# First attention: reciprocals of the softmax repeated over partitions by two DMAs, the values' products moved half a group back, values in a ring of three

## The diff under test

1. The reciprocals of a pair of heads take another way to all partitions: VectorE inverts them, transposes them in blocks of 32x32, one DMA writes them to DRAM by rows, and a second one, issued once the first has landed, reads them back repeated over 64 partitions for each head, into one of two buffers `spread`. `widen`, the transposes of `spread_rinv` on TensorE and the copy `take_spread` on ScalarE are gone; `take_pv` waits for the second DMA.
2. `pv(i, 0)`, which stood in group `i` after `turn_qk`, stands at the start of group `i + 1`; `pv(i, 1)`, which stood there, stands after `score(i + 1, 2, 0)`, in the middle of it. `take_pv` moves with them. Nothing takes the place of `pv(i, 0)` between `turn_qk(i + 1, n)` and `turn(i, 3, 0)`. In the last group `pv(7, 0)` comes after the last `turn`.
3. The values go from the bank straight into a ring of three buffers; GpSimd's `place_v` is gone.
4. The DMAs of weights on the SyncE queue are interleaved with the new ones. The maxima are kept in the order of the tiles, without `STAT_AT`. The layer norms count in semaphores that all four stages share.

```diff
-            v_next = tmp("v_next", [P, TT, DH])
-            v = tmp("v", [P, TT, DH])
+            V_RING = 3
+            v = tmp("v", [P, V_RING, TT, DH])
             q_t = tmp("q_t", [P, HEADS, T], F32R)
             k_t = [tmp(f"k_t{n}", [P, T], F32R) for n in range(2)]
             probs = tmp("probs", [P, 2, PROBS])
             probs_t = tmp("probs_t", [P, HEADS, PROBS])
             nmax = tmp("nmax", [P, 2, TT])
             rowsum = tmp("rowsum", [P, HEADS, TT])
-            rinv = tmp("rinv", [P, HEADS, TT])
-            wide_rinv = tmp("wide_rinv", [P, TT, 2, DH])
-            spread = tmp("spread", [P, T])
+            rinv = tmp("rinv", [P, 2, 32])
+            rinv_t = tmp("rinv_t", [P, 2, 32])
+            spread = tmp("spread", [P, 2, T])
+            by_row = [nc.dram_tensor(f"a0_by_row{n}", (32, TT, 32), F32, kind="Internal").ap() for n in range(2)]
...
+                def spread_rinv(i, n):
+                    sp.wait_ge(rinv_turned, i * 2 + n + 1)
+                    after(sp, spread_in[n], 16 * i)
+                    sp.dma_start(by_row[n].rearrange("c t j -> t c j"), rinv_t[:, n, :]).then_inc(row_out[n], 16)
+                    sp.wait_ge(row_out[n], 16 * (i + 1))
+                    after(sp, o_ready, (i - 1) * 2 + n + 1)
+                    sp.dma_start(spread[:, n, :], by_row[n][0:2 * TT].rearrange("(h s) t j -> h (s t j)", h=2).rearrange(
+                        "h (o f) -> h o f", o=1).to_broadcast([2, DH, T])).then_inc(spread_in[n], 16)
...
-                for g in range(RAW + 2, G0):
-                    load_group(g)
-                    if g > RAW + 2:
-                        load_ug(g - RAW - 1)
-                for c in range(G0 - RAW - 1, UG_STEPS):
-                    load_ug(c)
+                for i in range(G0):
+                    spread_rinv(i, 0)
+                    if RAW + 2 + i < G0:
+                        load_group(RAW + 2 + i)
+                    spread_rinv(i, 1)
+                    if i and i + 1 < UG_STEPS:
+                        load_ug(i + 1)
...
-                def spread_rinv(i, n):
-
-                    pe.wait_ge(widened, i * 2 + n + 1)
-                    after(pe, o_ready, i * 2 + n)
-                    for t in range(TT):
-                        mm = pe.transpose(pv_bank[:, t * P:(t + 1) * P], wide_rinv[:, STAT_AT[t]].rearrange("p h r -> p (h r)"), ident[:])
-                    mm.then_inc(spread_out, 1)
-
                 def pv(i, n):
                     for c in range(CHUNKS):
                         pe.wait_ge(taken[c], i * HEADS + 2 * n + 2)
-                    pe.wait_ge(v_ready, i * TT + TT)
-                    pe.wait_ge(spread_ready, i * 2 + n + 1)
+                    pe.wait_ge(v_read, i * TT + TT)
+                    after(pe, o_ready, i * 2 + n)
                     for kt in range(TT):
                         for h in (2 * n, 2 * n + 1):
                             at = (h % 2) * DH
-                            mm = pe.matmul(pv_bank[at:at + DH, kt * P:T], v[:, kt, :],
+                            mm = pe.matmul(pv_bank[at:at + DH, kt * P:T], v[:, i % V_RING, kt, :],
                                            probs_t[:, h, TURN_AT[kt]:TURN_AT[kt] + (TT - kt) * P],
                                            start=(kt == 0), stop=(kt == TT - 1))
                     mm.then_inc(pv_done, 1)
...
                     if i:
-                        pv(i - 1, 1)
+                        pv(i - 1, 0)
                     score(i, 1, 2)
                     beside(0)
...
                     beside(2)
                     score(i, 2, 0)
+                    if i:
+                        pv(i - 1, 1)
                     turn(i, 1, 1)
...
                     turn(i, 2, 1)
-                    spread_rinv(i, 0)
                     turn(i, 2, 2)
                     if i < LAST:
                         for n in range(3):
                             turn_qk(i + 1, n)
-                    pv(i, 0)
                     if i == LAST:
                         put_out(1, 0, EARLY)
                     turn(i, 3, 0)
                     if i < LAST:
                         score(i + 1, 0, 2)
                     turn(i, 3, 1)
-                    if i < LAST:
-                        spread_rinv(i, 1)
                     turn(i, 3, 2)
                     if i < LAST:
                         score(i + 1, 0, 0)
                         score(i + 1, 0, 1)
-                spread_rinv(LAST, 1)
+                pv(LAST, 0)
                 put_out(2, 0, EARLY)
                 pv(LAST, 1)
                 put_out(3, 0, OUT_CHUNKS // 4)
...
-                def take_spread(i, n):
-                    act.wait_ge(spread_out, i * 2 + n + 1)
-                    act.copy(spread[:], pv_bank[:]).then_inc(spread_ready, 1)
...
-                    take_spread(i, 0)
                     if i < LAST:
                         round_qk(i + 1, 0)
                         round_qk(i + 1, 1)
...
                     if i < LAST:
-                        take_spread(i, 1)
                         exp(i + 1, 0, 2)
                 round_ug(LAST)
-                take_spread(LAST, 1)
...
-                    after(dve, v_ready, (i - 1) * TT + t + 1)
+                    after(dve, pv_done, (i - V_RING + 1) * 2)
...
-                        dve.tensor_copy(v_next[:, t, :], project_bank(i, t)[:, QK_COLS:COLS]).then_inc(v_read, 1)
+                        dve.tensor_copy(v[:, i % V_RING, t, :], project_bank(i, t)[:, QK_COLS:COLS]).then_inc(v_read, 1)
...
-                    dve.reciprocal(rinv[:, pair, :], rowsum[:, pair, :]).then_inc(inverted, 1)
+                    dve.reciprocal(rinv[:, n, 0:2 * TT].rearrange("p (h s) -> p h s", h=2), rowsum[:, pair, :]).then_inc(inverted, 1)
+
+                def turn_rinv(i, n):
+
+                    dve.wait_ge(inverted, i * 2 + n + 1)
+                    after(dve, row_out[n], 16 * i)
+                    dve.transpose(rinv_t[:, n, :], rinv[:, n, :]).then_inc(rinv_turned, 1)
...
                 def take_pv(i, n):
                     dve.wait_ge(pv_done, i * 2 + n + 1)
-                    dve.tensor_tensor(o_t[:, i * 2 + n, :], pv_bank[:], spread[:], ALU.mult).then_inc(o_ready, 1)
+                    dve.wait_ge(spread_in[n], 16 * (i + 1))
+                    dve.tensor_tensor(o_t[:, i * 2 + n, :], pv_bank[:], spread[:, n, :], ALU.mult).then_inc(o_ready, 1)
...
                     maxima(i, 1, 0)
+                    if i:
+                        take_pv(i - 1, 0)
                     take_turned(i, 0)
                     if i < LAST:
                         take_qk(i + 1, 1)
@@ -688,26 +694,28 @@
                     invert(i, 0)
                     if i < LAST:
                         take_qk(i + 1, 2)
+                    turn_rinv(i, 0)
                     maxima(i, 2, 0)
                     maxima(i, 3, 2)
                     if i < LAST:
                         take_qk(i + 1, 3)
+                    take_turned(i, 1)
+                    maxima(i, 3, 1)
                     if i:
                         take_pv(i - 1, 1)
-                    take_turned(i, 1)
-                    maxima(i, 3, 1)
                     take_turned(i, 2)
                     maxima(i, 3, 0)
                     if i < LAST:
                         rest_qk(i + 1, 0)
                         rest_qk(i + 1, 1)
                     invert(i, 1)
-                    take_pv(i, 0)
+                    turn_rinv(i, 1)
                     if i < LAST:
                         maxima(i + 1, 0, 2)
                     take_turned(i, 3)
                     if i < LAST:
                         maxima(i + 1, 0, 0)
+                take_pv(LAST, 0)
                 take_pv(LAST, 1)
...
-                def widen(i, n):
-
-                    pool.wait_ge(inverted, i * 2 + n + 1)
-                    after(pool, spread_out, i * 2 + n)
-                    pair = rinv[:, 2 * n:2 * n + 2, :]
-                    by_tile = wide_rinv[:].rearrange("p s h r -> p h s r")
-                    pool.tensor_copy(by_tile[:, 0], pair[:, 0, :].rearrange("p (s o) -> p s o", o=1).to_broadcast([P, TT, DH]))
-                    pool.tensor_copy(by_tile[:, 1], pair[:, 1, :].rearrange("p (s o) -> p s o", o=1).to_broadcast([P, TT, DH])).then_inc(
-                        widened, 1)
-
-                def place_v(i):
-                    pool.wait_ge(v_read, i * TT + TT)
-                    after(pool, pv_done, i * 2)
-                    pool.sem_inc(passed, 1)
-                    for t in range(TT):
-                        pool.tensor_copy(v[:, t], v_next[:, t]).then_inc(v_ready, 1)
...
-                    place_v(i)
                     if i + 2 < G0:
                         rest_weights(i + 2)
                     if i < LAST:
                         for t in range(2):
                             add_rotated(i + 1, t)
-                    widen(i, 0)
                     if i < LAST:
```

(59 more changed lines are left out.)

3 lines of the change are left out of this document (1 added, 2 removed).

## The program it belongs to

```python
HQ, HK, DH = (32, 8, 64)          # B, T, D = 4, 512, 256
q = (x @ Wq).reshape(B, T, HQ, DH).transpose(0, 2, 1, 3)
k, v = ...                        # 8 heads of keys and values, each used by 4 heads of queries
q, k = rotated by position
scores = jnp.einsum('bhqd,bhkd->bhqk', q, k) * scale, causal
attn = jax.nn.softmax(scores, axis=-1)
out = jnp.einsum('bhqk,bhkd->bhqd', attn, v)
out = out.transpose(0, 2, 1, 3).reshape(B, T, HQ * DH)
return out @ Wo
```

## Baseline

| | us |
|---|---|
| median of three runs | 346.67 |
| span of the profiled execution, slowest core (core 1) | 343.9 |
| spans of the eight cores | 341.4 to 343.9 |
| TensorE (PE) busy | 329.1 (96%) |
| VectorE (DVE) busy | 236.9 (69%) |
| ScalarE (ACT) busy | 213.8 (62%) |
| GpSimd (POOL) busy | 166.5 (48%) |

### Its profile

How to read it: one execution, slowest core, us unless ns; L and a number is a source line. 1 busy time by engine, 2 the same in 40 slices (tenths; PEclk the granted TensorE clock), 3 DMA queues, 4 the chain that set the end, 5 groups by cost and what they waited for, 6 DMA issues and landing times.

```text
span 343.9 us, 6948 instructions; the slowest of 8 cores (341.4 to 343.9 us)
## 1 busy us (share of the span) xinstructions
PE 329.1 (96%) x2253; PEld 270.8 (79%) x2253; DVE 236.9 (69%) x735; ACT 213.8 (62%) x556; POOL 166.5 (48%) x210
## 2 busy tenths in 40 slices
PE   8969999999999999999999999999999999999993
PEld 3749878797887978779687878887899867758992
DVE  3478889798897988989855015673357787743984
ACT  3267978879788897878965310483525788812430
POOL 0644255269576586655121150039855996411431
PEclk9998999999999999999999999999999999999998
DMA  7179310011010010100100000400263123000000
GB/s 221 69 174 314 129 48 19 14 50 30 2 31 3 0 32 1 32 1 2 33 1 0 3 0 2 153 0 11 112 194 90 48 70 108 2 0 2 2 2 30
DMA packets 6515, 17.51 MB, mean 51 GB/s; under 512 B 1488, under 2 KB 2128, under 8 KB 6096
## 3 DMA queue, kind: packets, MB, share of 16 engines
q1 hardware_dynamic: 6480, 17.07, 16.4%
HBM read 16.81 MB, written 0.26 MB: 50 GB/s over the span
## 4 chain that ended last, share of the span: by engine, by line
PE 83%; DVE 6%; POOL 5%; issue 3%; ACT 2%; POOLq 0%; DVEq 0%; ACTq 0%
PE bank L358 12%; PE bank L394 11%; PE bank L374 10%; PE bank L323 9%; PE bank L407 8%; PE bank L1581 5%; PE bank L1261 4%; PE bank L1274 3%; PE bank L993 3%; PE bank L346 3%; PE bank L135 2%; PE bank L383 2%; PE bank L1021 2%; PE bank L1296 2%; POOL w_a L1140 2%
## 5 line engine op out<-in xcount | busy, mean ns | idle before, releaser
L528 ACT ACTIVATE a_probs<-bank,a_nmax 128x256 f32<-128x256 f32 (+3 forms) x128 | 66.8, 529 | 12.9 <-DVE a_nmax L626 10.5
L626 DVE CUSTOM_DVE_ANT_0 bank<-bank,mask_rows 128x256 f32<-128x256 f32 (+3 forms) x128 | 60.9, 509 | 11.3 <-PE bank L358 11.1
L358 PE MATMUL bank<-a_k_t,a_q_t 128*128 128x256 f32 (+2 forms) x256 | 62.1, 351 | 2.2 <-ACT a_probs L528 1.2
L536 ACT COPY a_probs_t<-bank 128x512 f32<-128x512 f32 x64 | 36.6, 588 | 24.7 <-PE bank L374 24.3
L374 PE MATMUL bank<-ident,a_probs 128*128 128x128 f32 x320 | 50.0, 276 | 0.0
L745 POOL TENSOR_TENSOR a_qk<-a_q_cos,a_q_sin 128x320 f32<-128x320 f32 x32 | 27.9, 873 | 39.5 <-DVE a_q_sin L617 39.2
L358 PEld LDWEIGHTS bank<-a_k_t,a_q_t 128*128 128x128 f32 x256 | 39.2, 192 | 5.0 <-issue 2.7
L374 PEld LDWEIGHTS bank<-ident,a_probs 128*128 128x128 f32 x320 | 39.2, 142 | 4.9 <-ACT a_probs L528 1.3
L323 PE MATMUL bank<-a_w_qkv,x_t 128*128 128x384 f32 x192 | 39.8, 346 | 0.9 <-issue 0.9
L394 PE MATMUL bank<-a_probs_t,a_v 128*64 128x512 f32 (+3 forms) x256 | 38.0, 439 | 0.7 <-ACT a_spread L540 0.7
L323 PEld LDWEIGHTS bank<-a_w_qkv,x_t 128*128 128x128 f32 x192 | 32.7, 190 | 2.2 <-issue 1.1
(11 more groups left out here) (174 smaller groups left out, 660.9 us busy)
## 6 DMA issues: line engine op xcount, KB each, us to landing
a_w_raw<-in_w_qkv SPq DMA_DIRECT2D x8, 384.0 KB, 4.5
w_raw<-in_w_experts SPq DMA_DIRECT2D x5, 512.0 KB, 3.5
a_ug_raw<-in_w_ug SPq DMA_DIRECT2D x8, 256.0 KB, 2.9
a_w_out<-in_w_o SPq DMA_DIRECT2D x1, 2048.0 KB, 14.2
raw_room<-in_w_experts SPq DMA_DIRECT2D x4, 512.0 KB, 4.3
down<-in_w_dp SPq DMA_DIRECT2D x1, 1024.0 KB, 7.5
raw_room<-in_w_qk SPq DMA_DIRECT2D x1, 1024.0 KB, 5.8
a_o_t<-in_x_cols SPq DMA_DIRECT2D x1, 512.0 KB, 3.9
```

The source lines that it names most:

```text
L358: mm = pe.matmul(s_bank[c][:, col:col + wide], q_t[:, h, t * P:(t + 1) * P], k_t[m][:, 0:wide], start=(m == 0 and (t, col) == tiles[0]), s ...
L528: e = act.activation(probs[:, h % 2, PROB_AT[t]:PROB_AT[t] + w], s_bank[c][:, col:col + w], ACT.Exp, bias=nmax[:, h % 2, s:s + 1], scale=- ...
L536: act.copy(probs_t[:, h, 512 * c:512 * (c + 1)], t_bank[c][:]).then_inc(taken[c], 1)
L626: m = dve.tensor_tensor_reduce(at, at, mask_rows[:, T - (t + 1) * P:], -1.0, -MASKED, ALU.add, ALU.min, nmax[:, h % 2, s:s + 1])
```

## Measured

Slower: a run takes 6.9% more time than it did.

The kernel takes 370.48 us (four runs, 370.17 to 370.68) against 346.75 us before (four runs, 346.41 to 347.03): ratio 1.0685, 95% interval 1.0664 to 1.0706, or 23.7 us slower. The forecast was 355.5 us, at most 359.5. The direction was right, the size was not: the forecast loss was 9 us.

A forecast was written before the change was run, and what follows sets the result against it. TensorE was taken to bound the first attention. Transposes and a wait removed (-8 us), idle time behind `turn_qk` (+16) and `take_pv` in VectorE's dense stretch (+1) sum to +9, so 355.5 us, within 350.5 to 359.5.

The forecast's parts named there:

- A gap of some 2.3 us opens behind the transposes of queries and keys in each of seven groups: First attention, between `turn_qk` and `turn(i, 3, 0)`: without `pv(i, 0)` TensorE idles some 2.3 us, waiting for ScalarE's last exponentials.
- The gap costs its own length, 16 us in all: First attention: TensorE's idle time behind `turn_qk` adds about 16 us, as the moved products cost their 2.3 us elsewhere.
- Seven gaps: First attention: only the seven groups that have a `turn_qk` get an idle stretch of some 2.3 us on TensorE.
- the 0.7 us wait for the copied reciprocals: Last group, ahead of one `pv`: TensorE's 0.7 us wait for the copied spread goes, part of the 8 us gain.
- The transposes of the reciprocals give back 0.47 us a block, about 7.5 us in all, and VectorE's denser order costs 0.1 to 0.2 us a group: First attention: sixteen transpose blocks leave TensorE, saving about 7.5 us; `take_pv` in VectorE's dense stretch adds 1 us in all.
- The two DMAs cost nothing, with over half a group of room: The reciprocals' way over DRAM: its two DMAs have some 10 us before their result is wanted, so cost nothing.
- The rival named in the forecast: Head 3's exponentials end much sooner, idle time under 0.5 us a group, about 341 us; chance of faster 0.09.

## Review

### Why the direction was right and the size was wrong

The main cause of the 23.7 us is the move of the values' products, not the way of the reciprocals. With the DMAs reduced to the first group, so that nothing waited for them later, the kernel took 370.2 us with the products moved and 349.8 us with them at their old places, though the latter still lost some 10 us to one wait for a DMA in group 0. With the products at their old places and the second DMA split in two, one for each head, so that each landed in 3.0 us, the rest of the change came out at 343.4 us, 3.1 us faster than before.

- **"A gap of some 2.3 us opens behind the transposes of queries and keys in each of seven groups."** Right in place, releaser and size: TensorE stands idle 2.21 us there, released by ScalarE's last exponentials, and the stretch from those transposes to the next work is 3.77 us long against 3.72 before. ScalarE's chain begins at the transposes, so nothing that was taken from ScalarE ahead of them could shorten it.

- **"The gap costs its own length, 16 us in all."** This is the first step that failed, a term that was left out: the idle time also brought the clock down. In four of the six groups measured the granted clock fell to 0.50, 1.2 GHz, behind the gap and stayed low for a little over 3 us; these groups took 24.6 us, the others 23.1. Behind the gap of the last group it fell too, and the matmuls there took 1.7 us more. With eight empty matmuls put in each gap every group took 23.1 us at the full clock, and the kernel 361.8 us instead of 370.5: the clock cost 8.7 us, more than a third of the loss (7.8 us of it can be counted in the first attention, the rest lies outside it). In the kernel before TensorE has no idle stretch over 1.25 us in the first attention, and a clock of 1.00 from 36 to 216 us. The Trainium skill, "TensorE: Matmul & The Clock Gate", section "What's actually happening", names two states of the clock, 1.2 GHz for an idle array and 2.4 GHz for a busy one; the windows here agree, with 1.00 and 0.50 and mixtures of the two only where a window spans the change.

- **"Seven gaps."** There were eight. In the last group there are no transposes of queries, but the output's matmuls need a score bank and so wait for the same exponentials: 2.19 us idle. The product that was moved away had covered that too. The forecast had read the 0.7 us wait for the copied reciprocals in that group as a gain and had not asked what the bank waits for.

- **"The transposes of the reciprocals give back 0.47 us a block, about 7.5 us in all, and VectorE's denser order costs 0.1 to 0.2 us a group."** The removal is real but was priced at what TensorE spent, not at what the group then waits for. With the products at their old places the group went from 21.1 to 20.56 us, 0.55 us and not 0.91, as TensorE now waits 0.29 us for VectorE's copy of the turned probabilities ahead of one pair of transposes. In the moved order the small waits are larger: an undisturbed group is 2.0 us longer than before, and 2.3 us of gap less 0.9 us of transposes make 1.4 of it; 0.6 us are waits, of which 0.16 us for GpSimd's rotated keys shows ahead of the transposes. Of the other 0.4 us, 0.2 are spent ahead of one projection, waiting for VectorE's copy of the values; the rest wasn't traced.

- **"The two DMAs cost nothing, with over half a group of room."** Right for this order, though both figures behind it were off. The reciprocals took 10.5 us from the 32x32 transpose to their landing where that was followed, all of the 10 us that the forecast gave them; the room in the kernel after was larger, 20.2 us for one pair of heads (102.60 to 122.82) and 18.7 for the other. With the DMAs in the first group alone the kernel took 370.2 us, no different. But the step had a side that it didn't ask for. With the products at their old places the room is 7.5 us, so the same DMA is late by 8.0 us in group 0 and by 1.8 to 3.0 us in groups 1 to 6, and the kernel took 363.4 us: simply putting the products back would not have saved the change.

- **The rival named in the forecast**, that ScalarE would be done much sooner and the idle time under 0.5 us, is refuted by ScalarE's timeline: it works from 134.04 to 137.07 us without a break, as it did from 121.64 to 124.68 us before.

Adding up: 9 us forecast; 8.7 us for the clock, by the run with the gaps filled; 2.2 us for the eighth gap and 3 us for small waits (0.6 instead of 0.15 us in seven groups), by the rows of the trace. That makes 23 us of the 23.7 measured.

What stays open: why the clock falls behind four gaps of six and not behind all, as the gaps are alike to 0.01 us. With one of the two products of a group at its old place and the other still moved, the kernel took 371.9 us, no better than with both moved. Some 7 us of that is the wait for the slow DMA in group 0. In the later groups TensorE waits 0.60 and 1.19 us at the start of the group instead, where the other product had stood, and the clock falls there too. What this order costs with the faster DMA wasn't tried.

### What to carry to other kernels

Before work is moved along a full engine, look at what it covers: if the next instruction starts exactly as another engine's chain ends (here at 124.73 against 124.68 us), the work is a filler, and its place is worth its whole length. On TensorE an idle place of 2 us cost about half as much again by the clock here. Matmuls that nobody needs are a quick probe for that second part: they gave back 8.7 of 23.7 us. When a transfer's latency is what forces such a move, look first at the transfer: its shape was cheaper to change (3.0 us to landing instead of 7.3 to 8.6) than the order of the engine that sets the time.

### What the runs showed of the hardware

- The broadcast of 2 x 2 KB of DRAM to 128 partitions, 256 KB, took 7.3 to 8.6 us with the two heads as its outermost dimension, and as two DMAs of 128 KB with 64 partitions outermost each took 3.0 us (2.7 to 4.3), the second issued some 0.5 us behind the first. In the slow form the DMA share of its stretches was 0.13 at 49 GB/s, about two of the 16 engines. The Trainium skill, "DMA: Bandwidth & Descriptors", section "Rules for kernel authors", says that an outermost dimension smaller than 16 confines a DMA to that many engines; the share and the gain from the other shape agree with it.
- An idle stretch of 2.21 us on TensorE, with the engine busy on both sides, was followed in four groups of six by a little over 3 us at a granted clock of 0.50. Shorter ones were as well: two waits of 0.60 and 1.19 us with 0.7 us of work between them, in four groups of five with one product at its old place. A gap of 0.49 us, with empty matmuls in the rest, never was.
- The small DMA that writes the transposed reciprocals to DRAM (16 KB) took 1.93 to 1.96 us in groups 1 to 6, and 4.97 us in group 0 beside the big loads, before the broadcast could be issued. The way over DRAM costs this ahead of the broadcast's own time.
